# Output projection folded into v, logits by transposes, GpSimd's scatters moved into the same graph

## What was changed

The projection is folded into v: instead of v, attention, then a product with Wo, TensorE makes relu(v) transposed (vT, with its bias in ScalarE's activation), multiplies it by Wo (this result is called v from here on), and attention then gives the projected output directly, with the probabilities as weights and 256 columns of v as the moving side. The transposed high and low parts of v take the place of those of the attention output. The matmuls that added v's bias fall away. The probabilities are transposed tile by tile, each after its own exponentials. The router's logits are turned by four transposes, and VectorE adds their two halves; the ranks take five wider matmuls instead of fourteen. The residual and the statistics of the second normalisation are done in the graph that they belong to instead of in the next. GpSimd waits for the shifts of graph g first, then does the second normalisation of graph g - 1, its row numbers, all eight scatters of graph g - 2, the base addition of graph g - 1, the first normalisation's root for graph g + 2, and the negated mask.

Parts cut from the diff: declarations of tiles and semaphores, the set-up before the first graph, the transfers' order on the sync queue (x_res is loaded first in a graph), and the ends of the first stage.

```diff
@@ -443,20 +439,18 @@
 
                 def graph(g, q, pair, first=False, last=False, load_after=True):
 
-                    if not early(g):
-                        scatter(g - 2, 1 - q, range(EARLY_TILES))
+                    wait_apart(pool, shift_ready, 4 * g + 4)
                     if not first:
                         root("2", g - 1, xn2_ready)
                         apply2(g - 1, q, pair)
+                        write_ids(g - 1, q, pair)
                     if not early(g):
-                        scatter(g - 2, 1 - q, range(EARLY_TILES, T))
-                    if not first:
-                        write_ids(g - 1, q, pair)
+                        scatter(g - 2, 1 - q)
+                    if not first and not last:
                         base(g - 1, q)
                     if load_after:
                         root("1", g + 2, xn_ready)
                     if not last:
-                        wait_apart(pool, shift_ready, 4 * g + 4)
                         neg_of_mask(g + 1)
 
...
+                def vT(g, c):
+                    act.wait_ge(vT_psum, 2 * g + c + 1)
+                    bias = bias_qkv[:, 2, c:c + 1]
+                    act.activation(vT_hi[:, c, :], bank[c][:], ACT.Relu, bias=bias).then_inc(vT_hi_ready, 1)
+                    act.activation(bank[c][:], bank[c][:], ACT.Relu, bias=bias).then_inc(vT_relu, 1)
...
                 def graph(g, q, pair, first=False, last=False):
 
+                    if not early(g):
+                        route_exp(g - 2)
                     if not last:
                         apply1(g + 1)
-                    if not early(g):
-                        route_exp(g - 2)
                     if not first:
                         act.wait_ge(inv_ready, g)
                     def v_of(i):
                         act.wait_ge(v_psum, 2 * g + i + 1)
-                        act.activation(v_hi[:, 2 * i:2 * i + 2, :].rearrange("p t d -> p (t d)"), bank[i][:],
-                                       ACT.Relu).then_inc(v_hi_ready, 1)
-
-                    for t in range(T):
+                        act.copy(v_hi[:, 2 * i:2 * i + 2, :].rearrange("p t d -> p (t d)"), bank[i][:]).then_inc(v_hi_ready, 1)
+
+                    def exp_of(t):
                         act.wait_ge(shift_ready, 4 * g + t + 1)
                         act.activation(prob[:, t, :], prob[:, t, :], ACT.Exp, bias=neg_max[:, t:t + 1], scale=-1.0,
                                        accum_out=row_sum[:, t:t + 1]).then_inc(prob_ready, 1)
-                    for i in range(2):
-                        v_of(i)
-                    for m in range(T):
-                        act.wait_ge(probT_psum, 4 * g + m + 1)
-                        act.copy(probT_hi[:, m, :], bank[4 + m][:]).then_inc(probT_hi_ready, 1)
-                        if 1 <= m <= C and not last:
-                            xnT(g + 1, m - 1)
-                    for c in range(C):
-                        act.wait_ge(o_psum, 2 * g + c + 1)
-                        act.copy(oT_hi[:, c, :], bank[c][:]).then_inc(o_hi_ready, 1)
+
+                    def probT(t):
+                        act.wait_ge(probT_psum, 4 * g + t + 1)
+                        act.copy(probT_hi[:, t, :], bank[4 + t][:]).then_inc(probT_hi_ready, 1)
+
+                    exp_of(0)
+                    exp_of(1)
+                    v_of(0)
+                    exp_of(2)
+                    v_of(1)
+                    probT(0)
+                    exp_of(3)
+                    probT(1)
+                    probT(2)
                     if not last:
-                        qk(g + 1, 0)
-                        qk(g + 1, 1)
+                        for c in range(C):
+                            xnT(g + 1, c)
+                    probT(3)
                     if not first:
                         route_in(g - 1)
-                    if not last:
-                        qk(g + 1, 2)
-                    if not last:
-                        qk(g + 1, 3)
+                    if last:
+                        route_logits(g - 1)
+                        return
+                    qk(g + 1, 0)
                     if not first:
                         route_logits(g - 1)
+                    qk(g + 1, 1)
+                    qk(g + 1, 2)
+                    qk(g + 1, 3)
+                    for c in range(C):
+                        vT(g + 1, c)
 
                 def route_in(g):
                     for c in range(C):
...
@@ -675,7 +683,8 @@
 
                     dve.wait_ge(logits_psum, g + 1)
                     step[0] += 1
-                    dve.tensor_copy(logits[:].rearrange("p t e -> p (t e)"), bank[3][:, 0:T * E]).then_inc(route_step, 1)
+                    dve.tensor_reduce(logits[:], bank[3][:, 0:T * 2 * E].rearrange("p (t h e) -> p t e h", t=T, h=2),
...
@@ -815,49 +823,53 @@
                     add_mask(3)
                     if late:
                         weights_and_ranks(g - 2, 1 - q)
-                    if not first:
-                        residual(g - 1, q, 0)
+                    rest_of_v(g, 0)
                     if late:
                         places(g - 2)
-                    if not first:
-                        residual(g - 1, q, 1)
-                    rest_of_v(g, 0)
+                    rest_of_v(g, 1)
                     if late:
                         places_top(g - 2)
-                    rest_of_v(g, 1)
+
+                    def probT(t):
+                        dve.wait_ge(probT_hi_ready, 4 * g + t + 1)
+                        lo_of(probT_lo[:, t, :], bank[4 + t][:], probT_hi[:, t, :]).then_inc(probT_lo_ready, 1)
+
+                    probT(0)
                     if late:
                         slots_out(g - 2, 1 - q)
-                    for m in range(T):
-                        dve.wait_ge(probT_hi_ready, 4 * g + m + 1)
-                        lo_of(probT_lo[:, m, :], bank[4 + m][:], probT_hi[:, m, :], False).then_inc(probT_lo_ready, 1)
-                        if 1 <= m <= C and not last:
-                            xnT(g + 1, m - 1)
+                    probT(1)
+                    probT(2)
+                    if not last:
+                        for c in range(C):
+                            xnT(g + 1, c)
+                    probT(3)
                     dve.reciprocal(row_inv[:], row_sum[:]).then_inc(inv_ready, 1)
-                    if not first:
-                        stats2(g - 1, q)
                     if load_after:
                         stats1(g + 2)
-                    for c in range(C):
-                        dve.wait_ge(o_hi_ready, 2 * g + c + 1)
-                        lo_of(oT_lo[:, c, :], bank[c][:], oT_hi[:, c, :], False).then_inc(o_lo_ready, 1)
-                    if not last:
-                        for u in range(2 * C):
-                            if u == C and not first:
-                                for c in range(C):
-                                    route_in(g - 1, c)
-                            qk(g + 1, u)
                     projected(g, 0)
-                    if not first and not last:
-                        route_choose(g - 1)
-                    projected(g, 1)
-                    if last:
+                    residual(g, 1 - q, 0)
+                    if not first:
                         for c in range(C):
                             route_in(g - 1, c)
+                    projected(g, 1)
+                    residual(g, 1 - q, 1)
+                    stats2(g, 1 - q)
+                    if last:
+                        route_choose(g - 1)
+                        return
+                    qk(g + 1, 0)
+                    qk(g + 1, 1)
...
@@ -1017,6 +1025,14 @@
                                    xnT_hi[:, c, :], xnT_lo[:, c, :], c == 0, c == C - 1)
                     i.then_inc(qk_psum, 1)
 
+                def vT(g, c2):
+
+                    dst = bank[c2][:]
+                    for c in range(C):
+                        i = split3(dst, w_hi["v"][:, c, c2 * P:(c2 + 1) * P], w_lo["v"][:, c, c2 * P:(c2 + 1) * P],
...
@@ -1038,18 +1054,17 @@
                 def route_logits(g):
                     wait_apart(pe, logitsT_ready, g + 1)
                     for t in range(T):
-                        i = pe.matmul(bank[3][:, t * E:(t + 1) * E], logitsT[:, t * P:(t + 1) * P], fold[:], start=True, stop=True)
+                        i = pe.transpose(bank[3][:, t * 2 * E:(t + 1) * 2 * E], logitsT[:, t * P:(t + 1) * P],
+                                         ident[0:2 * E, 0:2 * E])
                     i.then_inc(logits_psum, 1)
 
                 def route_ranks(g):
 
                     pe.wait_ge(chosen_ready, g + 1)
-                    for t in range(T + 1):
-                        dst = bank[2][:, t * E:(t + 1) * E]
-                        if t < T:
-                            i = pe.matmul(dst, before[:], chosen_bf[:, t, :], start=True, stop=(t == 0))
```

(143 more changed lines are left out.)

55 lines of the change are left out of this document (24 added, 31 removed).

## What the kernel has to compute

```python
h = layernorm(x)
v, q, k = relu(h @ Wv + bv), relu(h @ Wq + bq), relu(h @ Wk + bk)
att = softmax((q @ k.T) * adj - 9e15 * (1 - adj))
x = x + relu((att @ v) @ Wo + bo)
h = layernorm(x)                       # tokens: 32 * 512
probs = softmax(h @ router_w.T); top 2 of 8, renormalised
x = x + h + sum over the two experts: weight * (gelu(h @ w1 + b1) @ w2 + b2)
```

## Where the time went without the edit

| | |
|---|---|
| median of 3 runs | 1530.03 us (1529.74 to 1531.7) |
| the profiled execution: its own time / its span | 1531.08 us / 1529.4 us |
| busy: TensorE, VectorE, ScalarE, GpSimd | 1433.9 / 1224.5 / 929.6 / 991.8 us |
| window of 500 to 940 us (graphs only): TensorE, VectorE, ScalarE, GpSimd busy | 436.13 / 384.44 / 251.18 / 255.58 of 440 us |
| the same window: granted TensorE clock | 1.00 of full speed |
| window of 1010 to 1500 us (experts only): TensorE busy | 479.12 of 490 us |
| GpSimd's 256 indirect scatters of rows | 255.2 us, 997 ns each |

### One profiled run, no edit

One profiled execution on the slowest core, in us unless ns is written; L12 is line 12 of the kernel. 1 busy time (PEld: TensorE's weight loads), 2 busy tenths in 40 slices (PEclk: granted clock), 3 DMA queues, 4 the chain that ended last, 5 costly groups with the idle time before them and its releaser, 6 DMA issues. The chain is left out here.

```text
span 1529.4 us, 38265 instructions
## 1 busy us (share of the span) xinstructions
PE 1433.9 (94%) x9886; PEld 1283.1 (84%) x9887; DVE 1224.5 (80%) x3738; ACT 929.6 (61%) x1939; POOL 991.8 (65%) x951
## 2 busy tenths in 40 slices
PE   5999999999999999999999999589999999999992
PEld 4888888888888888888888888379999999999992
DVE  5789988988998898888889888767777767776661
ACT  4555565655556555555656555357777777777771
POOL 4254565466556646655664664768888888888886
PEclk9999999999999999999999999779999999999996
DMA  8433333433343333334334332278999888998875
GB/s 267 162 113 134 132 112 124 140 112 113 125 146 109 122 126 139 113 125 150 112 122 149 109 118 93 90 178 149 147 149 151 147 136 147 144 147 146 141 109 63
DMA packets 146291, 203.09 MB, mean 133 GB/s; under 512 B 14326, under 2 KB 103306, under 8 KB 146250
## 3 DMA queue, kind: packets, MB, share of 16 engines
q0 software_dynamic: 52560, 75.73, 28.1%
q1 hardware_dynamic: 93508, 126.77, 26.1%
q10 hardware_dynamic: 184, 0.15, 0.0%
HBM read 110.12 MB, written 92.48 MB: 132 GB/s over the span
## 5 line engine op out<-in xcount | busy, mean ns | idle before, releaser
L432 POOL DMA_INDIRECT rows_dram<-rows,slot x256 | 255.2, 997 | 354.8 <-DVE slot L739 275.9
L1275 POOL DMA_INDIRECT out_rows<-y,token x270 | 424.4, 1572 | 92.1 <-issue 45.7
L1410 PE MATMUL bank<-xT_hi,now 128*128 128x256 f32 x540 | 164.6, 305 | 0.0
L542 ACT ACTIVATE prob<-prob,neg_max 128x512 f32<-128x512 f32 x128 | 92.1, 720 | 102.2 <-DVE neg_max L794 102.2
L1412 PE MATMUL bank<-xT_hi,now 128*128 128x256 f32 x540 | 152.9, 283 | 0.0
L1410 PE MATMUL bank<-w_hi,h_hi 128*128 x540 | 152.5, 282 | 0.0
L1411 PE MATMUL bank<-xT_lo,now 128*128 128x256 f32 x540 | 152.5, 282 | 0.0
L1411 PE MATMUL bank<-w_lo,h_hi 128*128 x540 | 152.3, 282 | 0.0
L1412 PE MATMUL bank<-w_hi,h_lo 128*128 x540 | 151.9, 281 | 0.0
L495 ACT ACTIVATE xn<-x_norm,norm_bias,rstd 128x256 f32<-128x256 f32 x128 | 66.6, 591 | 117.3 <-POOL norm_bias L402 117.3
L628 DVE TENSOR_TENSOR qk_lo<-bank,qk_hi 128x512 fp32r<-128x512 f32 x128 | 88.1, 689 | 54.2 <-ACT bank L513 54.0
(11 more groups left out here) (217 smaller groups left out, 4953.2 us busy)
## 6 DMA issues: line engine op xcount, KB each, us to landing
xrow<-rows_dram SPq DMA_DIRECT2D x135, 272.0 KB, 3.7
adj_t<-in_adj SPq DMA_DIRECT2D x32, 1024.0 KB, 5.4
x_norm<-in_x SPq DMA_DIRECT2D x32, 512.0 KB, 3.5
x_res<-in_x SPq DMA_DIRECT2D x32, 512.0 KB, 4.1
out_rows<-x SPq DMA_DIRECT2D x32, 512.0 KB, 2.9
out_rows<-y,token POOLq DMA_INDIRECT x270
w_lo<-in_L_ffn_w SPq DMA_DIRECT2D x16, 256.0 KB, 5.9
rows_dram<-rows,slot POOLq DMA_INDIRECT x256, 2.5
```

Source lines behind the costliest of these rows:

```text
L432: pool.indirect_dma_start(rows_dram, bass.IndirectOffsetOnAxis(ap=slot[:, q, k, t:t + 1], axis=0), rows[:, q, t, :], None).then_inc(scatte ...
L542: act.activation(prob[:, t, :], prob[:, t, :], ACT.Exp, bias=neg_max[:, t:t + 1], scale=-1.0, accum_out=row_sum[:, t:t + 1]).then_inc(prob ...
L1275: pool.indirect_dma_start(out, bass.IndirectOffsetOnAxis(ap=token[:, s, t:t + 1], axis=0), y[:, s, t, :], None, compute_op=ALU.add).then_i ...
L1410: pe.matmul(dst, a_hi, b_hi, start=start, stop=False)
```

## Forecast, written ahead of the run

The prediction took TensorE to bound the graphs, busy 436 of 440 us. Its terms summed to -1.3 us, perhaps another 0.2; a graph 1.2 us shorter, 32 times, is 39 us: 1491 us, range 1468 to 1516.

## Measured

Change in run time: +7.2%.

The changed kernel takes 1639.46 us (1638.53 to 1642.28, 4 runs) against 1529.88 us of the kernel before (4 runs): a ratio of 1.0717, 95% interval 1.0699 to 1.0736. The profiled execution took 1639.93 us and spans 1638.2 us. The experts' blocks at the end are as they were: TensorE is busy 479.10 of 490 us there (1110 to 1600 us), before 479.12. The loss lies in the graphs: VectorE's reciprocal of the row sums, once in each graph, starts at 600.62 us and again at 634.71, so a graph takes 34.1 us; before it took 29.3 (606.90 to 841.40 in eight graphs).

The account below looks back on a forecast made before the run.

Parts of the forecast that it names:

- TensorE's work: TensorE in each graph: fewer or narrower matmuls, summing to -1.3 us, for a graph of about 27.8 us.
- finer waits: TensorE in each graph: waiting tile by tile for the exponentials may give another 0.2 us.
- the logits' transposes: Router logits on TensorE: four transposes replace small matmuls that took 1.05 us per graph, saving 0.5 us.
- the rank matmuls: Ranks on TensorE: nine fewer matmuls per graph, put at -0.4 us from the pitch of narrow ones.
- the 29.0 us that the saving was taken from: Graph time before the change, with TensorE as the bound: eight graphs in 232 us.
- GpSimd was to start at the last shift: GpSimd's loop: same work started three microseconds earlier, closing in about 27 us and no longer binding.
- VectorE was to keep its work: VectorE's loop: 25.3 us busy per graph unchanged, the loop counted at 27.5 to 28.5 us.
- The strongest way to a slower kernel: VectorE's queue, expert choice in front, delays scores beyond TensorE's saving: 29.8 us per graph, 1555 us; chance of slower 0.08.

## Afterwards

### Why the prediction was wrong

The main cause of the 110 us: in nearly every graph two small VectorE instructions that lie ahead of the q and k remainders stood still while GpSimd worked beside them, the negated mean of the second statistics 2.79 us instead of 0.17 until GpSimd's base addition ended, and the shifted logits 1.33 us instead of 0.19 until its mask ended. The scores waited 3.96 us for the remainders, and TensorE, idle so long, ran their first half at half its clock. With the base addition moved ahead of the scatters, nothing else touched, the changed kernel took 1470.64 us; with a useless addition, which nobody waits for, then put among the scatters where VectorE makes the negated mean, 1551.14 us.

Point by point:

- TensorE's work was to shrink by 1.3 us per graph, perhaps 0.2 more from finer waits, so that a graph takes about 27.8 us. The mechanism held: with the addition moved, TensorE was busy 27.6 us per graph (248.77 in nine) against 29.2 before (233.96 in eight), 1.6 us less. Single terms were off: the logits' transposes saved 0.64 us instead of 0.5, the rank matmuls 0.23 instead of 0.4 (14 in 0.37 us before, 5 in 0.14 after). That a graph then took 27.87 us is in part luck, as the 29.0 us that the saving was taken from, read as eight graphs in 232 us, was too low: from 606.90 to 841.40 us a graph took 29.3 us, and in the first half of the graphs 29.3 and 30.7 in turn (VectorE's reciprocals at 366.86, 396.13 and 426.82 us). So the kernel with the addition moved was even 20 us faster than predicted.
- GpSimd was to start at the last shift, so that its loop no longer binds. As a loop it did not: GpSimd stood idle 13.46 us in a graph of 34.1. But starting it elsewhere also moved its base addition beside other VectorE instructions, and the prediction looked only at when its results were ready.
- VectorE was to keep its work (25.3 us busy per graph), with a loop of 27.5 to 28.5 us. This is the step that failed: VectorE was busy 28.8 us in a graph (600.62 to 634.71 us), and 25.0 again once the addition was moved (225.31 in nine). The durations came from the kernel before, where the negated mean of the second statistics ran beside a scatter and took 0.17 us; beside the addition it took 2.79, and the shifted logits went from 0.79 to 1.33. Against what they take when nothing holds them, that is 3.76 us together. The sign was there to be read: in the kernel before, the shifted logits took 0.79 us at a size that takes 0.19 elsewhere.
- The strongest way to a slower kernel was to be VectorE's queue, which delays the scores with the choice of experts in front, at 29.8 us per graph. VectorE did delay the scores, but not by that order alone: with the same order and the addition moved, TensorE waited 0.23 us. And the price was too low, 34.1 us came.
- The clock had no term. The idle stretch halved the granted clock for twelve score matmuls (0.50 from 618 to 623 us); with TensorE kept busy through the wait, and the standing instructions left as they were, a graph took 31.65 us instead of 34.11.

The sum closes: 2.62 and 1.14 us of standing still and 2.46 us of clock make 6.22 us; from 34.11 to 27.87 us, the graph of the kernel with the addition moved, it is 6.24.

With the negated mean and the variance made by reductions at the same place, GpSimd's program unchanged, the kernel took 1492.43 us: the form of the instruction that meets the addition decides. These reductions had ended by the addition's recorded start, but in another run a reduction from SBUF to SBUF lies wholly within a GpSimd instruction and takes its usual 0.21 us. That a shared port is what they wait for is what the Trainium skill's page SBUF — State Buffer states in its section Who interferes with whom; the durations agree with its rule, but no run here shows the port itself.

### What to carry to other kernels

When work on GpSimd is moved in time, look up which VectorE instructions will then run beside it: one that reads two SBUF tensors, or one SBUF tensor in a form like tensor_scalar, may stand still for the rest of the GpSimd instruction, however small it is. The profile counts this as busy time; it shows as a small instruction with a duration far above others of its shape, and as an end that falls on the end of GpSimd's instruction. A wait on TensorE can cost more than its length: behind 3.96 us of idle time the matmuls ran at half the clock for 5 us, 2.46 us more per graph.

### What the runs showed of the hardware

- A VectorE instruction of four elements per partition stood 2.79 us beside a GpSimd addition of 2.40 us, and its record begins 0.36 us before the addition's; written as a reduction it took 0.16 us there.
- Beside GpSimd's multiply-and-subtract a reduction of 64 elements from SBUF to SBUF kept its 0.21 us, and a cast of 8 elements took up to 0.37 us instead of 0.17.
- TensorE's first twelve score matmuls behind an idle stretch of 3.96 us started 0.43 us apart, at a granted clock of 0.50; without the idle stretch 0.23 us.
- GpSimd's multiply-and-subtract with two numbers per partition took 1219 ns for 256 elements, the multiply-and-add of the same size 555 ns. The second operation was all that differed in it; why, no run shows.
